# One preln block with dense attention and graph attention: row statistics taken beside the residual, three stages in one program, the edge loop of TensorE written out

### What is the reference?

```python
h = jnp.maximum(_layernorm(x), 0.0)
scores = (q @ k.T) / scale * adj               # q from key, k, v: 512 wide
scores = jnp.where(jnp.abs(scores) < 1e-05, -1e9, scores)
x = x + softmax(scores) @ v @ Wm.T + bm
h = jnp.maximum(_layernorm(x), 0.0)
Wh = einsum('nf,hfd->hnd', h, W)
e = leaky_relu(Wh @ a1 [:, :, None] + Wh @ a2 [:, None, :], 0.2)
att = softmax(jnp.where(adj > 0, e, NEG))
enc = elu(einsum('hnm,hmd->hnd', att, Wh)) # put side by side: 4096 x 512
out = relu(enc @ W1.T + b1); out = relu(out @ W2.T + b2); out = relu(out @ W3.T + b3)
x = x + out @ W4.T + b4
```

### What does the change do?

`attention` takes bn_stats of each residual tile right after `finish`, and its mean and variance into `row_sums`, which stays on chip. `head_features` makes scale and shift of all 32 tiles at once from it. `head_features`, `graph_attention` and `mlp` share one block without barriers between them; semaphores passed in `made` order them, and buffers are laid out so that edges can be loaded as `h_t` comes free. TensorE's loop over the 8 blocks of the edge stage is written out, 8 times per group. In `mlp` the bias b4 enters by a matmul of ones with three bf16 parts of b4 instead of an addition on GpSimd, and the positive part of the elu is taken by ScalarE.

```diff
                     pairs(0, 1)
                     finish(ended, 0)
+                    row_statistics(ended, 0)
                     pairs(1, ROUNDS - 1)
                     finish(ended, 1)
+                    row_statistics(ended, 1)
                 for j in range(RING):
                     if j + 1 < RING:
                         product(b, ROUNDS - 1, j + 1)
                     negate(b, JP - RING + j)
 
+                if ended is not None:
+                    row_variances(ended)
                 dve.wait_ge(least_done, b * JP + JP)
...
+            def row_statistics(b, s):
+                wait_alone(dve, res_done, 1 + b * 2 + s + 1, sems.dve)
+                nc.vector.bn_stats(row_stats[:, s], res[:]).then_inc(stats_done, 1)
+
+            def row_variances(b):
+                wait_alone(dve, stats_done, b * 2 + 2, sems.dve)
+                for s in range(2):
+                    nc.vector.bn_aggr(block_sums[:, s], row_stats[:, s]).then_inc(sums_done, 1)
+                wait_alone(dve, sums_done, b * 2 + 2, sems.dve)
+                nc.vector.tensor_copy(row_sums[:, bass.ds(b * 2, 2)], block_sums[:])
...
                 for s in range(2):
                     finish(b, s, banks)
+                    row_statistics(b, s)
+                row_variances(b)
...
+                    if n:
+                        pool.wait_ge(stats_done, n)
                     pool.dma_start(res[:], xv[n]).then_inc(res_in, 16)
...
-            def reciprocal_spread(p):
-                pool.wait_ge(spread_done, p + 1)
-                if p >= 2:
-                    pool.wait_ge(h_done, 2 * (p - 2) + 2)
-                nc.gpsimd.tensor_tensor(scale[:, p % 2], spread[:, p % 2], power[:, p % 2], ALU.pow).then_inc(rstd_done, 1)
+            pool.wait_ge(spread_done, 1)
+            nc.gpsimd.tensor_tensor(scale[:], spread[:], power[:], ALU.pow).then_inc(rstd_done, 1)
 
             def add(q):
                 pool.wait_ge(h_done, q + 1)
                 pool.wait_ge(added, 1 + q)
                 nc.gpsimd.tensor_tensor(h_sum[:, 0], h_sum[:, 0], x_tile[:, q % XBUF], ALU.add).then_inc(added, 1)
 
-            for p in range(2):
-                reciprocal_spread(p)
-            for p in range(PAIRS):
-                add(2 * p)
-                if p + 2 < PAIRS:
-                    reciprocal_spread(p + 2)
-                add(2 * p + 1)
+            for q in range(TILES):
+                add(q)
...
-                act.wait_ge(shift_done, q // 2 + 1)
+                act.wait_ge(shift_done, 1)
                 act.wait_ge(x_in[q // 2 % (XBUF // 2)], q // XBUF * 32 + 32)
                 x = x_tile[:, q % XBUF]
-                nc.scalar.activation(x, x, ACT.Relu, scale=scale[:, k, n:n + 1], bias=shift[:, k, n:n + 1]).then_inc(h_done, 1)
+                nc.scalar.activation(x, x, ACT.Relu, scale=scale[:, q:q + 1], bias=shift[:, q:q + 1]).then_inc(h_done, 1)
...
-            for p in range(2):
-                stats_of(2 * p)
-                stats_of(2 * p + 1)
-                spread_of(p)
-                shift_of(p)
-            for p in range(PAIRS):
-                for q in (2 * p, 2 * p + 1):
-                    low(q)
-                    if q:
-                        copy_exponents(q - 1)
-                    if p + 2 < PAIRS:
-                        stats_of(q + 4)
-                    if q and q % T == 0:
-                        copy_rows(q // T - 1)
-                if p + 2 < PAIRS:
-                    spread_of(p + 2)
-                    shift_of(p + 2)
+            nc.vector.tensor_scalar(spread[:], row_sums[:, :, 1], EPS, None, ALU.add).then_inc(spread_done, 1)
+            dve.wait_ge(rstd_done, 1)
+            nc.vector.scalar_tensor_tensor(out=shift[:], in0=row_sums[:, :, 0], scalar=-1.0, in1=scale[:],
+                                           op0=ALU.mult, op1=ALU.mult).then_inc(shift_done, 1)
+            for q in range(TILES):
+                low(q)
+                if q:
+                    copy_exponents(q - 1)
+                if q > T and q % T == 1:
+                    copy_rows(q // T - 1)
             copy_exponents(TILES - 1)
...
                 if gr == 0:
+                    for p in range(PIECES):
+                        sp.wait_ge(made["feature_done"], 4 * (p // 2 + 1))
+                        load_edges(0, p)
+                    for stored, value in made["rows"]:
+                        sp.wait_ge(stored, value)
                     for h in range(2):
                         load_s(0, 0, h)
-                    for p in range(PIECES):
-                        load_edges(0, p)
+                    made["store_stages"](PIECES, TILES // CHUNK)
...
+            act.sem_inc(below_done, RING)
+            act.wait_ge(*made["gates"])
+            act.wait_ge(*made["features"])
...
-            dve.sem_inc(below_done, RING)
-            dve.sem_inc(head_step, 14)
             dve.sem_inc(cells_used, RING)
+            dve.wait_ge(*made["features"])
+            dve.wait_ge(*made["mean"])
+            dve.wait_ge(*made["columns"])
+            dve.wait_ge(*made["factors"])
+            for stored, value in made["stages"]:
+                dve.wait_ge(stored, value)
+            for done, value in made["parts"]:
+                dve.wait_ge(done, value)
             for gr in range(GROUPS):
                 heads(gr, START, (gr - 1, BLOCKS - 1, GROUP - 1) if gr else None)
                 with dve.Fori(1, BLOCKS) as b:
                     heads(gr, b, (gr, b - 1, GROUP - 1))
-            for step in range(STEPS):
-                combine(GROUPS - 1, BLOCKS - 1, GROUP - 1, step)
-            for step in range(2):
-                correct(GROUPS - 1, BLOCKS - 1, step)
+            def last_steps(k0, k1):
+
+                for k in range(k0, k1):
+                    if k < STEPS:
+                        combine(GROUPS - 1, BLOCKS - 1, GROUP - 1, k)
+                    else:
+                        correct(GROUPS - 1, BLOCKS - 1, k - STEPS)
+
+            made["last_steps"] = last_steps
...
-                wait_alone(pe, cells_done, n + 1, sems.pe)
+                pe.wait_ge(cells_done, n + 1)
...
+            pe.sem_inc(head_step, 14)
+            for done, value in (*made["products"], *made["parts"], made["columns"]):
+                pe.wait_ge(done, value)
             for gr in range(GROUPS):
 
-                with pe.Fori(0, BLOCKS) as b:
+                for b in range(BLOCKS):
                     for h in range(GROUP):
                         if gr:
                             pe.wait_ge(parts_in[h], 32)
-                        wait_alone(pe, head_step, 14 + (head_number(gr, b, h) - 2) * 7 + 2, sems.pe)
+                        pe.wait_ge(head_step, 14 + (head_number(gr, b, h) - 2) * 7 + 2)
                         for c in range(CHUNKS):
...
+                pe.wait_ge(bias_step, 12)
                 for s in subs:
                     pe.wait_ge(out_done, b * SUBS + s + 1)
+                    nc.tensor.matmul(psum[:, 6 + s % 2, :], ones[:], b4_terms[:], start=True, stop=False)
                     products(psum[:, 6 + s % 2, :], 2, lambda a, t: a3[:, a, t, s * P:(s + 1) * P],
-                             lambda b, t: w4[:, b, t, :]).then_inc(last_done, 1)
+                             lambda b, t: w4[:, b, t, :], False).then_inc(last_done, 1)
 
             def step(i, par, half_i):
...
+            pe.wait_ge(*made["third_head_summed"])
             turn(0, 0, range(4))
             pe.wait_ge(weight_low, 4)
...
-            def exp_neg(b):
-                act.wait_ge(neg_done, b * 2 + 1)
+            def exp_neg(b, par):
+                act.wait_ge(neg_done, b + 1)
                 nc.scalar.activation(neg[:], neg[:], ACT.Exp).then_inc(exp_done, 1)
+                nc.scalar.activation(enc[par], enc[par], ACT.Relu).then_inc(exp_done, 1)
...
-                dve.wait_ge(neg_done, b * 2 + 1)
-                nc.vector.tensor_scalar(enc[par], enc[par], 0.0, -1.0, ALU.max, ALU.add).then_inc(neg_done, 1)
 
             def elu(b, par):
-                dve.wait_ge(neg_done, b * 2 + 2)
-                dve.wait_ge(exp_done, b + 1)
-                nc.vector.tensor_tensor(enc[par], enc[par], neg[:], ALU.add).then_inc(elu_done, 1)
+                dve.wait_ge(exp_done, b * 2 + 2)
+                nc.vector.scalar_tensor_tensor(out=enc[par], in0=neg[:], scalar=-1.0, in1=enc[par],
+                                               op0=ALU.add, op1=ALU.add).then_inc(elu_done, 1)
...
             elu(0, 0)
+            made["last_steps"](0, 2)
             low_turned(0, 0, range(4))
+            made["last_steps"](2, 10)
             signs(1, 1, 1)
...
-            with pool.Fori(0, BLOCKS // 2) as it:
-                for par in range(2):
-                    pool.wait_ge(x_in[par], it * 16 + 16)
-                    nc.gpsimd.tensor_tensor(x1[:, par], x1[:, par],
```

(116 more changed lines are left out.)

70 lines of the change are left out of this document (35 added, 35 removed).

### What does the profiler show before the change?

How to read it: one execution, slowest core, us unless ns; L and a number is a source line. 1 busy time by engine, 2 the same in 40 slices (tenths; PEclk the granted TensorE clock), 3 DMA queues, 4 the chain that set the end, 5 groups by cost and what they waited for, 6 DMA issues and landing times. The chain is left out here.

```text
span 3375.0 us, 90500 instructions
## 1 busy us (share of the span) xinstructions
PE 3091.9 (92%) x29156; PEld 2413.8 (72%) x29156; DVE 2501.9 (74%) x4470; ACT 2068.1 (61%) x3262; POOL 294.3 (9%) x361
## 2 busy tenths in 40 slices
PE   7988599999999999999947799999999999999777
PEld 4446466666666666666425699999999999999633
DVE  3666788888888888888356787777778787777676
ACT  1544444444444444444234699888889998999344
POOL 0221000000000000000044300000000000000112
PEclk8999799999999999999978899999999999999889
DMA  4444323333333333333131311111124111111233
GB/s 145 153 158 101 65 71 81 81 81 81 81 81 82 82 81 81 85 77 81 22 105 52 127 49 46 46 46 49 46 77 143 52 57 56 46 49 52 88 114 127
DMA packets 205750, 269.59 MB, mean 80 GB/s; under 512 B 12192, under 2 KB 152736, under 8 KB 203232
## 3 DMA queue, kind: packets, MB, share of 16 engines
q1 hardware_dynamic: 195808, 224.37, 21.0%
q0 software_dynamic: 9728, 41.95, 7.3%
HBM read 271.20 MB, written 62.19 MB: 99 GB/s over the span
## 5 line engine op out<-in xcount | busy, mean ns | idle before, releaser
L1437 PE MATMUL psum<-x_parts,upper 128*128 128x195 bf16 x8192 | 1189.2, 251 | 75.9 <-DVE num L1351 39.6
L1437 PE MATMUL psum<-x_parts,lower 128*128 128x130 f16 x8192 | 1188.5, 223 | 0.0
L1301 ACT ACTIVATE gate<-s_row,gate_d 128x512 int8<-128x512 f32 x1792 | 1109.7, 709 | 127.7 <-DMA s_row<-srow_dram 73.1
L1437 PEld LDWEIGHTS psum<-x_parts,upper 128*128 128x128 fp8e4 x8192 | 805.8, 98 | 68.1 <-issue 65.6
L1437 PEld LDWEIGHTS psum<-x_parts,lower 128*128 128x128 fp8e4 x8192 | 809.2, 99 | 14.0 <-issue 14.0
L487 PE MATMUL psum<-h_t,g 128*128 128x256 f16 x6144 | 679.7, 274 | 49.4 <-DVE strip L549 35.0
L487 PEld LDWEIGHTS psum<-h_t,g 128*128 x6144 | 603.3, 98 | 126.5 <-issue 50.2
L1333 DVE TENSOR_TENSOR lower<-gate,edges 128x512 int32<-128x512 int32 x512 | 352.9, 689 | 56.2 <-DMA edges<-edge_dram 18.8
L504 PE MATMUL psum<-v,prob 128*128 (+1 forms) x1024 | 389.6, 380 | 0.0
L503 PE MATMUL psum<-v,prob 128*128 (+1 forms) x1024 | 389.6, 380 | 0.0
L502 PE MATMUL psum<-v,prob 128*128 (+1 forms) x1024 | 389.6, 380 | 0.0
(11 more groups left out here) (180 smaller groups left out, 3012.5 us busy)
## 6 DMA issues: line engine op xcount, KB each, us to landing
adj<-adjT SPq DMA_DIRECT2D x256, 256.0 KB, 2.7
edges<-edge_dram SPq DMA_DIRECT2D x64, 512.0 KB, 4.2
edge_dram<-adjT POOLq DMA_DIRECT2D x32, 512.0 KB, 11.9
s_row<-srow_dram SPq DMA_DIRECT2D x64, 256.0 KB, 3.3
key_t<-keyT SPq DMA_DIRECT2D x8, 1024.0 KB, 5.8
x_tile<-x SPq DMA_DIRECT2D x32, 256.0 KB, 3.1
value_t<-valueT SPq DMA_DIRECT2D x8, 1024.0 KB, 5.5
ht_dram<-h_stage SPq DMA_DIRECT2D x16, 512.0 KB, 2.9
```

Source lines behind the costliest of these rows:

```text
L1301: ins = nc.scalar.activation(gate[:, c % RING, a], s_row[:, h % 2], ACT.Sign, scale=1.0, bias=node["gate_d"][:, t:t + 1, gr * GROUP + h])
L1437: return nc.tensor.matmul(psum[:, h % 2 * SUBS + s, cols], stationary, x[:, h, tile].rearrange("p q c -> p (q c)"), start=start, stop=stop ...
```

### How fast was the old version?

| | us |
|---|---|
| median of three runs | 3367.2 (3363.51 to 3369.64) |
| the profiled execution | 3376.82 |
| its span | 3375.0 |
| TensorE busy | 3091.9 |
| VectorE busy | 2501.9 |
| ScalarE busy | 2068.1 |
| GpSimd busy | 294.3 |

### What was expected?

Four places matter, each bound by something else, TensorE in the edge stage with ScalarE next. Savings of 42 + 12 + 58 + 18 + 7 - 3 = 134 us take 3367 to 3233 us; predicted 3235, between 3195 and 3280.

### What happened to the run time?

Run time went down by 4.3%.

The kernel after takes 3223.2 us (3218.62 to 3225.94, 4 runs), the kernel before 3366.72 us (4 runs too): 143.5 us less, ratio 0.9573, 95% interval 0.9556 to 0.9589. The profiled executions lie further apart, 3375.0 and 3220.6 us of span, 154.4 us, as the one of before was about 10 us above its median.

A forecast was written before the change was run, and what follows sets the result against it.

The forecast's parts named there:

- The edge stage: TensorE's loop in the edge stage: straight code removes the wait for issue and the slow clock behind it, 58 us saved.
- The bound that was to remain: Edge stage: ScalarE, with 1109.7 us of gates and some 60 us of waits for s_row, then sets about 1180 us.
- The 32 tiles: First half of the head features: with statistics ready, tiles go at about 2 us instead of 3.4, about 42 us saved.
- The statistics in the dense attention: Dense attention: 32 statistics of 0.68 us on VectorE, 22 us in all, charged at 3 us as TensorE is full.
- The start of the edge stage: First gates: edges loaded earlier, though the stage still waits for the last stored parts; 12 us saved.
- The start of the MLP: MLP start, where TensorE waits 22.5 us: weights, loads and first transposes overlap the last heads, 18 us saved.
- Inside the MLP: VectorE loses a 1.2 us pass a block and GpSimd its additions, TensorE gains 32 matmuls; 7 us saved.

### Why was the prediction right, and where its terms missed?

The prediction said 3235 us, between 3195 and 3280, and it took 3223.2. The main cause of the measured outcome is TensorE's loop over the eight blocks of the edge stage, now written out: the stage gained 77.2 of the 154.4 us between the two traces. At each of the 14 jumps back TensorE stood still 2.5 to 3.2 us, in the first group of heads a second time for about 2 us, and behind ten of them it ran about 3 to 7 us at half its clock. Writing the loop out, with its waits made plain, and nothing else, in the kernel before, gave 74.7 us where the whole change gave 143.5; putting the loop back into the kernel after cost 72 us by the medians and 67 by the ratios; and a loop with six jumps instead of fourteen cost 39.3 us of the stage instead of 78.0.

Point by point, the traces of before and after, with the runs that bear on them:

- **The edge stage, 58 us predicted, 77.2 measured.** The mechanism was right: the wait for issue and the slow clock behind it. The bound that was to remain was wrong. I took ScalarE with 1109.7 us of gates and some 60 us of its own waits for its loaded input s_row to set 1180 us. (Those two come to 1170, and from 1243 to 1180 it is 63 us, not 58. The 1138 us that I gave TensorE were too few as well: a window of 10 us with 144 matmuls counts those that reach over its ends, and at full clock they took 1165.9.) ScalarE kept 52.5 us of such waits, and TensorE, once started, never waited for it: TensorE was busy 1165.87 of 1165.90 us. ScalarE runs ahead by up to eight chunks, so its waits are slack as long as its busy time, 1094.6 us, is well below TensorE's; its other waits, 53.3 us for VectorE before, came with TensorE's stops: with the loop alone written out 12.1 us of them were left, and in the kernel after none. The prediction added ScalarE's idle time to its work as if both were fixed.
- **The 32 tiles, 42 us predicted, 20 measured in the traces and 22 by the medians (17 by the ratios) of a run with the statistics taken back.** That the tiles waited for their statistics was right, and so was the new rate, 2.0 us a tile. What set that rate was not tried: TensorE was busy 54.2 of the 64 us, at a clock of 0.85. Two sizes were off. The stretch was not 108 us but 90, so a tile had taken 2.8 us and not 3.4: dense attention ended at 1689 us and not near 1675, and the 25 us up to the first activation hold the last residual, the barrier and the first power. (With 2.0 us a tile, 108 us would have left 44, not 42.) And that start became 5.8 us longer, as one power of 32 columns on GpSimd takes 5.47 us where one of two columns took 0.73, ahead of the first tile.
- **The statistics in the dense attention, 3 us predicted, 0.2 measured.** VectorE worked 18.8 us longer beside a full TensorE; attention took 1258.1 us instead of 1257.9 between its first and last all-reduce, and 1257.9 again with the statistics taken away.
- **The start of the edge stage, 12 predicted, 7.3 measured.** The edges were there in time; the wait that is left, 16.0 us, is for the stored parts and the first gates and masks: the last stores are issued at 1887.7 and 1888.3 us and the first mask is made at 1893.9.
- **The start of the MLP, 18 predicted, 21.1 measured.** Transposes follow the last edge matmul after 1.5 us instead of 22.6.
- **Inside the MLP, 7 predicted, 20.3 measured.** I counted the pass taken from VectorE and weighed it against 32 more matmuls. What counts is the addition taken from GpSimd: with it back, the MLP took 180.4 us instead of 156.7, as VectorE's passes with two SBUF inputs ended only behind the addition and TensorE waited for them (the pass on a2t took 2.5 us on average instead of 0.7, the first sum into enc 9.3 instead of 2.7). The move of the relu to ScalarE, which I had put down as a gain, is a small loss in the traces: with it back on VectorE the MLP took 151.6 us. The whole kernel took 3217.8 us instead of 3223.2, with the intervals of the two ratios just touching.
- **Not in the sum:** 6.2 us in the second half of the head features, which stayed with the statistics taken back (98.7 us in both), so they come from the new order of the columns on GpSimd, from the new layout of h_t or from the shared block. Which of them is open; it wasn't tried apart. The traces show that ScalarE's wait for the first stored stage went from 9.2 us to 0.9, and TensorE's wait of 5.1 us for VectorE behind it is gone.

The total came near partly by luck, because misses of opposite sign met: 22 us too much for the tiles and 5 for the edge start, against 19 too little for the edge stage, 13 for the MLP, 3 each for its start and for the statistics, and 9 us that weren't in the sum (the 6.2 us and 2.5 us up to the end of the dense attention). That leaves 20 us more than the 134 us predicted, in the two traces; the medians lie 143.5 us apart.

### What carries over to other kernels?

A loop on the engine that is the bound costs a stop at each jump back, here 5.5 us a jump on average with the second stops and the slow clock behind them, and the profile shows it as "issue" or pins it on whichever engine happened to signal last; if a wait stands only at the loop's end though its semaphore is awaited in every pass, suspect the jump. Statistics and other small passes belong beside the stage whose bound is another engine, and the gain is the chain that they leave, not their busy time. When an engine's idle time is added to its work to find the next bound, first ask which waits were caused by the bound that is being removed.

### What did the runs show of the hardware?

- A jump back in TensorE's program of 1024 matmuls an iteration stopped it for 2.5 to 3.2 us at each of 14 jumps, in the first group of heads again for 1.5 to 2.2 us after six matmuls. At the boundary looked at (2.87 and 2.10 us) one instruction packet of about 1.2 us came just ahead of each stop. Streaming 16384 matmuls of straight code stopped it not once, 1165.87 us busy in 1165.90.
- After those two stops the granted clock was 0.50 for about 7 us, and a matmul took 0.32 us instead of 0.24. It fell so at ten of the 14 jumps; over the stage TensorE's busy time was 24.6 us longer.
- A VectorE pass of two SBUF inputs, 0.69 us long by itself, took 4.33 us when it started inside GpSimd's addition of 2048 columns (4.5 us), and ended 0.55 us after it. Passes on x that read one operand from PSUM took their usual 0.68 us beside such an addition.
- The power on GpSimd took 0.73 us for 2 columns and 5.47 us for 32. Ahead of the first one GpSimd stood still 8.8 us before and 9.7 us after, waiting for nothing that the profile shows; no run here takes it apart.
